# Gated slot attention on one core: key state turned by VectorE's blocks and HBM, exponents of turned logits made for two chunks at once, states, scores and output projection in other places

## The edit

The key state is copied from its bank by ScalarE, turned in 32x32 blocks by VectorE, stored to HBM by four transfers of SyncE and loaded as `s1` by two; the two transposes on TensorE and the copy after them are gone. The state's matmuls move ahead of the key projection (from behind the turn of the probabilities), the scores move ahead of `w2`, and the output projection ahead of `o`. The logits of two chunks are made turned by two products of 256 columns, in every second step; VectorE clips them and ScalarE takes the exponent, and the two transposes of `es` and ScalarE's copy are gone. VectorE turns the output's blocks behind `okT` in every step, and the keys' blocks one step ahead, late in the step. ScalarE's rounding of the turned output moves ahead of the gate. GpSimd's low parts of weights wait for the running sums. `scale_row` shares `hs_raw0`.

```diff
@@ sync
+            def store_s(n):
+                sp.wait_ge(s_blocks_made, n)
+                if n > 1:
+                    sp.wait_ge(s1_in, 32 * (n - 1))
+                for s in range(4):
+                    sp.dma_start(s_dram.rearrange("(b r) (s y) -> s r b y", r=32, s=4)[s],
+                                 s_blocks(n)[32 * s:32 * s + 32, :].rearrange("r (b y) -> r b y", b=4)
+                                 ).then_inc(s_blocks_out, 16)
+            def load_s(n):
+                sp.wait_ge(s_blocks_out, 64 * n)
+                for h in range(2):
+                    sp.dma_start(s1[:, P * h:P * h + P].rearrange("p (s x) -> p s x", x=32),
+                                 s_dram.rearrange("p (s h x) -> p h s x", h=2, x=32)[:, h]).then_inc(s1_in, 16)
...
-                if has_state(c):
-                    store_k(carried(u, c))
-                    if not c:
-                        load_k(carried(u, c), c % 2)
-                if i > 1 and not o_late(i, c, last):
+                if i > 1:
                     store_o(i - 1)
-                if has_state(c) and c:
-                    load_k(carried(u, c), c % 2)
-                if i > 1 and o_late(i, c, last):
-                    store_o(i - 1)
+                if has_state(c) and i > 1:
+                    store_s(carried(u, c))
                 if c == 2 and last:
                     sp.wait_ge(wq_lo_made, g + 1)
                     load_w(WV, g + 1)
                 if i > 1:
                     load_o(i - 1)
+                if has_state(c) and i > 1:
+                    load_s(carried(u, c))
...
+                if left and c != CB - 2:
+                    store_k(state_no(i + 1))
+                    load_k(state_no(i + 1), (c + 1) % 2)
@@ gpsimd
-            def low_part(m, n, made):
+            def low_part(m, n, made, sums):
+                pool.wait_ge(cumsT_made, 2 * sums)
@@ scalar
+            def exp_sT(pair):
+                turned = esT[pair % 2][:, :]
+                act.wait_ge(sT_clipped, pair + 1)
+                act.activation(turned, turned, ACT.Exp).then_inc(esT_made, 1)
...
                 if last and c == 1:
                     act.wait_ge(k_mm, i + 2)
                     w_split(WK, next_raw_in(WK, g))
+                def k_states():
+                    from_bank(state_of(states, 0), state_of(bank_c, 0), states_mm, carried(u, c), k_states_made)
+                if has_state(c) and i > 1:
+                    k_states()
                 act.wait_ge(ok_shifted, i)
...
-                if c == 3 and left:
-                    round_oT()
+                if left and c % 2:
+                    exp_sT((n - 1) // 2)
...
                 if left:
+                    round_oT()
                     act.wait_ge(g_mm, n)
                     act.activation(gate[(c + 1) % 2][:, :], bank_g(n)[:, :], ACT.Tanh, scale=0.5).then_inc(th_made, 1)
-                    from_bank(esT[(c + 1) % 2][:, :], esT_acc, esT_mm, n, esT_made)
-                if c < 3:
-                    round_oT()
...
-                    from_bank(s1[:, :], s1_acc, s1_mm, carried(u, c), s1_made)
@@ vector
+            def clip_turned(pair):
+                dve.wait_ge(sT_mm, pair + 1)
+                dve.tensor_scalar(esT[pair % 2][:, :], bank_e[:, :], CLAMP, -CLAMP, ALU.min, ALU.max
+                                  ).then_inc(sT_clipped, 1)
+            def turn_s_blocks(n):
+                dve.wait_ge(k_states_made, n)
+                if n > 1:
+                    dve.wait_ge(s_blocks_out, 64 * (n - 1))
+                dve.transpose(s_blocks(n).rearrange("p (b h x) -> p h b x", b=4, x=32),
+                              state_of(states, 0).rearrange("p h (b x) -> p h b x", x=32)).then_inc(s_blocks_made, 1)
...
-                if has_state(c):
-                    turn_k_blocks(i, carried(u, c))
                 if last and c == 3:
                     low_half(WG, g * 4 + 4, wg_lo_made, 0)
-                if i > 1 and not o_late(i, c, last):
-                    turn_blocks(i - 1)
                 if i + 2 <= STEPS:
                     rotate_q(i + 2, bank_qv, k_summed, i + 1)
...
-                if i > 1 and o_late(i, c, last):
+                if i > 1:
                     turn_blocks(i - 1)
+                if has_state(c) and i > 1:
+                    turn_s_blocks(carried(u, c))
...
-                if c == 3 and left:
-                    lo(per_block(oT_lo), turned_blocks(oT_raw), per_block(oT_hi), oT_hi_made, i - 1, oT_lo_made)
+                if left and c % 2:
+                    clip_turned((n - 1) // 2)
+                if left and c != CB - 2:
+                    turn_k_blocks(n, state_no(n))
...
                 dve.tensor_tensor(pT[:, :], bank_t[:, 0:H], enzT[:, :], ALU.mult).then_inc(pT_made, 1)
+                if i > 1 and left:
+                    lo(per_block(oT_lo), turned_blocks(oT_raw), per_block(oT_hi), oT_hi_made, i - 1, oT_lo_made)
                 if left:
                     make_gate((c + 1) % 2, n)
                     sum_es((c + 1) % 2, n, c == CB - 1)
                 mask_w2(i)
-                if i > 1 and c < 3:
-                    lo(per_block(oT_lo), turned_blocks(oT_raw), per_block(oT_hi), oT_hi_made, i - 1, oT_lo_made)
@@ tensor
+            def turned_logits(n, g):
+                pair, _ = half_of(n)
+                if pair:
+                    pe.wait_ge(sT_clipped, pair)
+                at = P * ((n - 1) % CHUNKS)
                 for r in range(2):
-                    mm = pe.transpose(esT_acc[:, P * r:P * r + P], es[slot][:, P * r:P * r + P], ident)
+                    mm = pe.matmul(bank_e[:, 2 * P * r:2 * P * r + 2 * P], ws2_part[:, g * H + P * r:g * H + P * r + P],
+                                   u_all[:, at:at + 2 * P], start=True, stop=True)
...
-                    pe.wait_ge(s1_made, carried(u, c - 1))
+                    pe.wait_ge(s1_in, 32 * carried(u, c - 1))
...
+                if has_state(c) and i > 1:
+                    add_states()                 # the states' four matmuls, as before
                 ...
                     project_turned(WK, i + 2, bank_kg).then_inc(k_mm, 1)
...
+                    if c % 2:
+                        turned_logits(n, of_group)
...
                 mm.then_inc(pT_mm, 1)
                 if left:
-                    pe.wait_ge(esT_made, i)
-                    turn_es(nxt, n)
-                ... # the states' matmuls
                     scores(n)
                 ... # w2, and o from the state
                 mm.then_inc(w2_mm, 1)
-                if has_state(c):
-                    scores(n)
-                    pe.wait_ge(k_states_made, carried(u, c))
-                    pe.wait_ge(esT_made, n)
-                    pe.wait_ge(cumsT_made, 2 * n)
-                    for r in range(2):
-                        mm = pe.transpose(s1_acc[:, P * r:P * r + P], states[:, 2 * P * r:2 * P * r + P], ident)
-                    mm.then_inc(s1_mm, 1)
-                elif left:
+                if left:
                     project_out()
                 ... # o
                 mm.then_inc(o_mm, 1)
-                if has_state(c):
-                    project_out()
```

More of the change, by code:

```diff
@@ L69, in gated_slot_attention_block @@
         x_dram = nc.dram_tensor("x_scratch", (1 + CHUNKS + STEPS, P, D), F32, kind="Internal").ap()
+        s_dram = nc.dram_tensor("s_scratch", (P, H), F32, kind="Internal").ap()
         o_dram, k_dram = [nc.dram_tensor(n, (P, F), F32, kind="Internal").ap() for n in ("o_scratch", "k_scratch")]
@@ L88, in gated_slot_attention_block @@
         ws1_raw = sb("ws1_raw", KT * 64)
-        scale_row = sb("scale_row", D)
         ws1_split = sb("ws1_split", KT * P, F32R)
@@ L102, in gated_slot_attention_block @@
         hs_raw = [sb(f"hs_raw{s}", KT * P) for s in range(2)]
+        scale_row = hs_raw[0]
         hs_hi = [sb(f"hs_hi{s}", KT * 2 * P, F32R) for s in range(2)]
@@ L108, in gated_slot_attention_block @@
         rope_a, rope_b = sb("rope_a", F), sb("rope_b", F)
-        esT = [sb(f"esT{s}", H) for s in range(2)]
+        esT = [sb(f"esT{s}", 2 * H) for s in range(2)]
         enzT = sb("enzT", H)
@@ L200, in gated_slot_attention_block @@
         q_mm, k_mm, v_mm, g_mm, s_mm, out_mm = [sem(n) for n in ("q_mm", "k_mm", "v_mm", "g_mm", "s_mm", "out_mm")]
[L201 to L204, removed]
+        a_mm, okT_mm, w2_mm, o_mm, states_mm, sT_mm = [
+            sem(n) for n in ("a_mm", "okT_mm", "w2_mm", "o_mm", "states_mm", "sT_mm")]
+        pT_mm, ok_mm, oT_mm = [sem(n) for n in ("pT_mm", "ok_mm", "oT_mm")]
+        k_states_made = sem("k_states_made")
+        s_blocks_made, s_blocks_out, s1_in = [sem(n) for n in ("s_blocks_made", "s_blocks_out", "s1_in")]
         q_turned, q_summed, k_turned, k_summed = [sem(n) for n in ("q_turned", "q_summed", "k_turned", "k_summed")]
@@ L207, in gated_slot_attention_block @@
             sem(n) for n in ("v_made", "states_made", "a_masked", "w2_masked")]
```

(117 more changed lines are left out.)

3 lines of the change are left out of this document (removed).

## The computation

```python
q, k, v = hs @ Wq.T, hs @ Wk.T, hs @ Wv.T            # 16 heads of 128, rope on q and k; B 4, T 512, D 512
s = clip(hs @ Ws1.T @ Ws2.T + bs2, -32, 32)          # 16 heads of 64 slots
es, enz = exp(s), exp(-cumlogsumexp(s, axis=time))
A = tril(q @ k.T * scale)
ok = enz * (A @ es)
qv = softmax(ok)
W2 = tril((qv * enz) @ es.T)
o = W2 @ v
o = o * rsqrt(mean(o * o) + EPS) * g_norm_weight * silu(hs @ Wg.T)
x = layernorm(hs + o @ Wo.T)
x = layernorm(x + x @ (ffn_w * scale).T + bias)
```

## Baseline

| what | value |
|---|---|
| median of 3 runs | 1357.0 us (1356.03 to 1358.9) |
| profiled execution | 1356.1 us, span 1354.3 us |
| granted TensorE clock | 0.999 |
| PE | 1338.4 us (99%), 9476 instructions |
| weight loads (PEld) | 1151.9 us (85%) |
| DVE | 1051.9 us (78%), 1854 instructions |
| ACT | 389.4 us (29%) |
| POOL | 474.4 us (35%) |
| chain that ended last | PE 91%, DVE 4%, DMA 2%, issue 1%, SyncE's queue 1% |
| HBM | 104 GB/s over the span |

### Its profile

The page is one execution under the profiler, slowest core; times in us unless marked ns, Lnnn a source line. Parts: engine busy times, 40 slices in busy tenths (PEclk is TensorE's granted clock), DMA queues, the critical chain, the costliest instruction groups (busy, mean ns, idle before and its releaser), DMA issues.

```text
span 1354.3 us, 24125 instructions
## 1 busy us (share of the span) xinstructions
PE 1338.4 (99%) x9476; PEld 1151.9 (85%) x9476; DVE 1051.9 (78%) x1854; ACT 389.4 (29%) x792; POOL 474.4 (35%) x406
## 2 busy tenths in 40 slices
PE   8999999999999999999999999999999999999998
PEld 7888888888888888888888888888888888888776
DVE  7977777787877777778887777778888777778787
ACT  5312212233222221223232122123232122212356
POOL 3332232235333232225433323324523332324355
PEclk9999999999999999999999999999999999999999
DMA  6232323433331333244333323333432232323443
GB/s 233 79 92 74 93 71 95 134 113 126 117 109 55 94 94 95 77 149 140 111 101 93 86 78 94 102 114 106 158 107 87 80 93 71 110 84 106 123 138 120
DMA packets 117759, 142.34 MB, mean 105 GB/s; under 512 B 13073, under 2 KB 70033, under 8 KB 115473
## 3 DMA queue, kind: packets, MB, share of 16 engines
q1 hardware_dynamic: 115344, 136.63, 33.3%
q10 hardware_dynamic: 2304, 4.20, 0.8%
HBM read 90.70 MB, written 50.07 MB: 104 GB/s over the span
## 4 chain that ended last, share of the span: by engine, by line
PE 91%; DVE 4%; DMA 2%; issue 1%; SPq 1%; POOL 0%; ACT 0%; POOLq 0%; DVEq 0%; ACTq 0%
PE bank_kg L1091 13%; PE bank_t L1091 13%; PE bank_qv L1091 13%; PE bank_kg L1111 5%; PE bank_a L1145 5%; PE bank_qv L1111 4%; PE bank_kg L1114 4%; PE bank_qv L1114 4%; PE bank_qv L1113 4%; PE bank_kg L1113 4%; PE bank_wo L1399 4%; PE bank_c L1363 3%; PE bank_wo L1376 3%; PE bank_wo L1275 3%; PE bank_wo L1380 2%; PE bank_wo L1279 1%
## 5 line engine op out<-in xcount | busy, mean ns | idle before, releaser
L581 POOL TENSOR_TENSOR rms<-var,minus_half 128x4 f32<-128x4 f32 x64 | 65.9, 1029 | 489.7 <-DVE var L1066 489.7
L750 ACT ACTIVATE prob<-prob 128x256 f32<-128x256 f32 x64 | 26.7, 418 | 619.1 <-DVE prob L1026 619.1
L1091 PE MATMUL bank_t<-wo_hi,oT 128*128 128x512 f32 x496 | 170.4, 405 | 0.0
L1111 PE MATMUL bank_kg<-hs_hi,w_hi 128*128 128x256 f32 x504 | 147.8, 293 | 0.0
L1114 PE MATMUL bank_kg<-hs_hi,w_lo 128*128 128x256 f32 x504 | 141.0, 280 | 0.0
L1113 PE MATMUL bank_kg<-hs_lo,w_hi 128*128 128x256 f32 x504 | 140.8, 279 | 0.0
L1111 PE MATMUL bank_qv<-hs_hi,w_hi 128*128 128x256 f32 x496 | 140.2, 283 | 0.0
L1113 PE MATMUL bank_qv<-hs_lo,w_hi 128*128 128x256 f32 x496 | 138.6, 279 | 0.0
L1114 PE MATMUL bank_qv<-hs_hi,w_lo 128*128 128x256 f32 x496 | 138.6, 279 | 0.0
L524 POOL TENSOR_TENSOR qT<-rope_a,rope_b 128x512 f32<-128x512 f32 x63 | 81.5, 1294 | 159.5 <-DVE rope_b L835 159.5
L530 POOL TENSOR_TENSOR kT<-rope_a,rope_b 128x512 f32<-128x512 f32 x63 | 81.9, 1300 | 125.6 <-DVE rope_b L835 125.6
(11 more groups left out here) (238 smaller groups left out, 3358.4 us busy)
## 6 DMA issues: line engine op xcount, KB each, us to landing
w_raw<-w_groups SPq DMA_DIRECT2D x16, 1024.0 KB, 7.2
x_scratch<-part SPq DMA_DIRECT2D x64, 256.0 KB, 2.0
hs_raw<-hs_cols SPq DMA_DIRECT2D x63, 256.0 KB, 3.6
o_scratch<-o_turning SPq DMA_DIRECT2D x252, 64.0 KB, 1.8
o_turning<-o_scratch SPq DMA_DIRECT2D x63, 256.0 KB, 2.8
k_scratch<-k_blocks SPq DMA_DIRECT2D x192, 64.0 KB, 1.8
kv<-k_scratch SPq DMA_DIRECT2D x48, 256.0 KB, 2.8
part<-x_scratch SPq DMA_DIRECT2D x48, 256.0 KB, 3.2
```

The source lines that it names most:

```text
L581: pool.tensor_tensor(rms[:, :], var[:, :], minus_half[:, :], ALU.pow).then_inc(rms_made, 1)
L1091: mm = pe.matmul(dst, x, y, start=start and n == 0, stop=stop and n == 2, **kw)
L1111: pe.matmul(out_cols, w_hi[m][:, w_cols], hi, start=k == 0 and x == 0, stop=False, skip_group_check=True)
```

## A guess before measuring

TensorE, busy for 99% of the span, was taken to bound the kernel. The terms summed as 1357 - 22 + 16 + 6 = 1357 us, less 5 us of stalls absorbed: 1352 us, range 1338 to 1364.

## On the chip

The edit cost 0.93% of the run time.

The changed kernel takes 1370.6 us (median of 4 runs, 1368.88 to 1372.79) against 1357.0 us before: a ratio of 1.0093, 95% interval 1.0073 to 1.0113, so 13.6 us slower. Its profiled execution took 1372.8 us, span 1371.0 us, granted clock 0.992 (0.999 before).

A forecast was written before the change was run, and what follows sets the result against it.

The forecast's parts named there:

- the list of places that give time back: Stalls at the three weight changes: 16 us in steps c = 1 (key weights), 6 us in steps c = 2 (value weights).
- TensorE bounds the plain step, and work taken off it counts whole: TensorE, all steps: 30 us of transposes come off, 8 us of turned products come on, net gain 22 us.
- The key weights' split holds the state's copy, and with it the keys' rotation: Step c = 1 of three weight changes: 3.6 us stall, plus 1.7 us at the probabilities; 16 us in three steps.
- The value weights delay the turned output: Step c = 2 of three weight changes: weights issued ahead of the turned output's load; about 3.8 us each, half taken, 6 us.
- I expect them to be partly absorbed, by 5 us: Stalls at the weight changes would not all be whole, taking 5 us off the sum of 1357 us.
- The way to the other side: Turned output lands late in ordinary steps too: 0.3 us in each of 63 steps, 1371 us; slower overall had 0.29.

The follow-up runs named there:

- A fourth edit: The changed kernel with step 63's output projection, ScalarE's rounding and VectorE's low part put behind the output product, gate and sums: 1372.0 us (1.0102).

## Afterwards

### Why the prediction was wrong

The forecast was 1352 us, range 1338 to 1364 us, faster; the kernel took 1370.6 us. The main cause of the outcome is the key state's new way over VectorE, SyncE and HBM, where ScalarE, VectorE and SyncE have to take it in between other work: with the state turned on TensorE again, and all else of the change kept, the kernel took 1348.1 us, 22.5 us less. The way itself is cheap; it is the waits at its exceptional places that cost. With three of these waits removed (ScalarE's copy of the state put ahead of its split of the key weights, the value weights loaded early, the first state turned by TensorE), and every later state still on its new way, the kernel took 1340.8 us. A fourth edit, at step 63, was in it too and gained nothing when tried alone, at 1372.0 us.

The step that failed is the list of places that give time back. The sum had two, both at the changes of weights, and put the first state and the last two steps at nothing. In the profiles steps 1 and 2 lost 9.6 us and the last two 5.8 us.

- **TensorE bounds the plain step, and work taken off it counts whole: right.** 22 us were forecast, 1.4 us a batch of four steps. A plain batch went from 81.13 to 79.51 us early in the kernel and from 79.24 to 77.59 us late: 1.6 us, or 26 us over 16 batches if all were plain. VectorE's added work cost nothing there, as forecast: with the state back on TensorE the plain batch took 80.19 us, 0.68 us more, about the price of three pairs of transposes at 0.22 us. But not all batches are plain. Outside the ten steps that lost time the gain was 12.5 us, where about 19 us were due (an estimate: each step at the gain of its place in a plain batch); no run shows the cause of the difference.
- **The key weights' split holds the state's copy, and with it the keys' rotation: right in mechanism, 16 us forecast, 11 us measured.** With the copy put ahead of the split the kernel took 1358.7 us, 11.9 us less, and the three steps 11.1 us less. The forecast had 3.6 us of stall at the gate projection and 1.7 us at the probabilities, each time; TensorE's waits there were 2.50 and 0.50 us in the first of the three steps. The forecast took 2.08 us for VectorE's low half from the trace of before; in the changed kernel it took 1.18 us at that place.
- **The value weights delay the turned output: right in mechanism, and mis-sized.** The prediction counted 3.8 us, three times, and took half, 6 us, "as the transfers may overlap". With these weights issued early the kernel took 1359.3 us, 11.3 us less, and the three steps 10.7 us less. Against the kernel before, these three steps lost 5.4 us where plain steps in the same place of a batch gained 4.4 us, so the change cost 9.8 us here. That the whole 3.8 us fits is in part luck: TensorE's waits were 2.50, 2.34 and 2.28 us, and much of the rest came behind them, as the granted clock fell after the first two (0.55 from 341 to 344 us, 0.50 from 663 to 665 us). The prediction had no term for the clock.
- **"I expect them to be partly absorbed, by 5 us": not borne out.** The gains measured at the two places, 11.9 and 11.3 us, are 23 us, against 17 us after this discount and 22 us before it. That 22 and 23 are so close is luck: the first term was some 5 us too high, the second some 5 us too low.
- **The first step is missing from the sum, and is the largest miss.** The prediction had no term for a wait for the state's own transfers. From the third step on TensorE's waits show none. But the first state is made at the end of its step and needed at the start of the second. TensorE waited 3.3 us for it and 2.6 us for the keys queued behind it, and worked on at half clock. The second step went from 16.7 to 24.5 us. With the first state turned by TensorE the kernel took 1362.7 us, 7.9 us less. The other 1.8 us of the 9.6 lie in step 1, ahead of the first wait for the state; it took 45.7 us in the changed kernel, 43.7 to 45.9 us in the six kernels made from it, and 43.9 us before, so how much of this is the change's is open.
- **The last two steps are missing too: 5.8 us in the profile.** They have no query and key projections, so the stores and the load of the turned output are not covered, and TensorE waited 3.7 us. How much of it is the change's is not settled: the three kernels with one edit elsewhere (the copy, the value weights, the first state) took 32.1 to 33.4 us for these two steps, against 30.1 us before and 35.9 us in the changed kernel's profile. At 32.1 us the wait was 1.4 us and the granted clock stayed at 1.00; at 35.9 us it was 3.7 us and the clock behind it 0.57. With the state on TensorE the two steps still took 32.8 us.
- **The way to the other side** was given as 0.3 us in each ordinary step, 1371 us. Its number is close to the measured one, but its mechanism is not what happened: ordinary batches got faster.

Left over are steps 18, 34 and 50, where ScalarE copies the output weights ahead of the state: 20.06 us each with the state over HBM against 19.49 us with it on TensorE, under 2 us in all. No run changed that alone.

### What to carry to other kernels

Work moved off the bounding engine and onto a longer way is won in every plain step and paid for at the irregular ones: walk through the first step, each step with extra loads and the last one separately, on each in-order engine and queue, before the gains are summed. Where a small copy that others wait for stands behind a long one in an engine's order, or a weight load behind a row of small stores, move it ahead; here two such moves are worth 11 to 12 us each. And do not discount a stall of the bounding engine for overlap that no row shows; look at its granted clock behind the stall as well, since here three waits of 7.1 us in all cost 10.7 us.

### What the runs showed of the hardware

- Behind a wait of TensorE of 3.3 us, up to 57.45 us, the granted clock fell from 1.00 to 0.50 (2.4 to 1.2 GHz) and stayed low through another wait until about 65 us. Eight matmuls of 256 columns then took 1.98 us, against 1.08 us at full clock. The Trainium skill, page "TensorE: Matmul & The Clock Gate", section "Part 1: The HAM clock gate", has the same two levels and the fall behind idle time; the trace agrees here. Not every wait was followed by a fall: behind one of 2.50 us the granted clock was 0.55 (341 to 344 us), behind another of 2.50 us it stayed at 1.00 (311.5 to 318 us).
- One and the same VectorE operation (w_lo, 128x1024, two operands in SBUF) took 2.08 us in the kernel before, where GpSimd worked beside it, and 1.18 us in the changed kernel, where GpSimd was idle. The Trainium skill, page "SBUF — State Buffer", section "SBUF: two separate sides", says that VectorE and GpSimd share one port pair, held as a lock; these two durations fit that, and no run here isolated it.
- The state's stores and loads raised the packets under 512 B from 13,073 to 91,408 (13,072 with the state on TensorE), and the landing of the other transfers of a step hardly moved: the output's stores 1.8 us before and after, its load 2.8 and 2.7 us, the keys' stores 1.8 and 2.1 us.
